# First attention block regrouped for the 32-column quarters of TensorE, with finer steps in the layers

**Trace summary.** The page is one execution under the profiler, slowest core; times in us unless marked ns, Lnnn a source line. Parts: engine busy times, 40 slices in busy tenths (PEclk is TensorE's granted clock), DMA queues, the critical chain, the costliest instruction groups (busy, mean ns, idle before and its releaser), DMA issues.

```text
span 1093.1 us, 22033 instructions
## 1 busy us (share of the span) xinstructions
PE 1001.0 (92%) x8344; PEld 749.4 (69%) x8344; DVE 815.3 (75%) x2204; ACT 721.1 (66%) x1978; POOL 626.0 (57%) x408
## 2 busy tenths in 40 slices
PE   5988999898999889998999988999899978999887
PEld 3975775567787557666788666667578855667566
DVE  5378789688657987787774878886875578877786
ACT  4436669867654567878864476788776455877783
POOL 5136857766433766678541485686642257675582
PEclk9999999999999999999999999999999998999999
DMA  6000000000000010000000100000000000010000
GB/s 183 2 1 21 25 6 10 21 11 11 1 16 11 20 25 12 11 11 11 16 7 1 30 10 21 11 20 12 10 1 21 1 1 21 1 31 1 11 21 20
DMA packets 16361, 18.45 MB, mean 17 GB/s; under 512 B 4437, under 2 KB 11393, under 8 KB 16257
## 3 DMA queue, kind: packets, MB, share of 16 engines
q1 hardware_dynamic: 16257, 17.06, 5.9%
HBM read 6.56 MB, written 2.10 MB: 8 GB/s over the span
## 4 chain that ended last, share of the span: by engine, by line
PE 55%; DVE 22%; ACT 17%; issue 3%; POOL 2%; DMA 1%; SPq 1%; POOLq 0%; ACTq 0%; DVEq 0%
ACT ta L466 9%; PE ps L866 8%; PE ps L878 8%; PE ps L798 6%; PE ps L1009 5%; PE ps L856 5%; PE ps L816 4%; PE ps L952 4%; DVE ta L678 3%; DVE nmax L685 2%; DVE tb L663 2%; PE ps L936 2%; DVE st L555 2%; DVE ss L669 2%; PE ps L1022 2%
## 5 line engine op out<-in xcount | busy, mean ns | idle before, releaser
L466 ACT ACTIVATE ta<-ps,nmax 128x128 f32<-128x128 f32 x512 | 180.4, 381 | 55.6 <-DVE nmax L685 55.2
L330 POOL TENSOR_TENSOR rstd<-arg,halfpow 128x2 f32<-128x2 f32 x96 | 73.0, 760 | 229.3 <-DVE arg L564 138.0
L361 POOL TENSOR_TENSOR ta<-ta,rsm 128x512 f32<-128x512 f32 x128 | 149.0, 1173 | 93.8 <-DVE rsm L690 93.5
L354 POOL TENSOR_TENSOR rn<-ss,halfpow 128x16 f32<-128x16 f32 x64 | 195.7, 3059 | 7.3 <-DVE ss L670 5.5
L878 PE MATMUL ps<-wqkv_s,xT 128*128 128x512 f32 x384 | 188.6, 618 | 8.0 <-DVE tb L663 5.4
L350 POOL TENSOR_TENSOR ta<-ta,tb 128x1024 f32<-128x1024 f32 x64 | 152.6, 2384 | 69.5 <-DVE tb L663 69.5
L866 PEld LDWEIGHTS ps<-vone,ta 128*128 128x128 f32 x1024 | 122.9, 194 | 16.9 <-ACT ta L416 9.5
L866 PE MATMUL ps<-vone,ta 128*128 128x65 f32 x1024 | 125.9, 275 | 4.3 <-ACT ta L416 4.2
L878 PEld LDWEIGHTS ps<-wqkv_s,xT 128*128 128x128 f32 x384 | 68.0, 194 | 70.3 <-issue 54.0
L798 PE MATMUL ps<-ident,ta 128*128 128x128 f32 x672 | 97.3, 281 | 20.2 <-DVE ta L678 17.7
L416 ACT ACTIVATE ta<-ps 128x512 f32<-128x512 f32 x128 | 71.7, 606 | 62.7 <-PE ps L856 62.6
(11 more groups left out here) (109 smaller groups left out, 2002.0 us busy)
## 6 DMA issues: line engine op xcount, KB each, us to landing
tb<-tb SPq DMA_DIRECT2D x64, 128.0 KB, 2.3
xin<-in_L_attn_x_dram SPq DMA_DIRECT2D x16, 128.0 KB, 2.1
out_dram<-x SPq DMA_DIRECT2D x16, 128.0 KB, 1.8
wqkv_s<-in_L_ffn_wqkv_dram SPq DMA_DIRECT2D x2, 768.0 KB, 8.0
w_raw<-in_L_ffn_w_dram SPq DMA_DIRECT2D x1, 682.0 KB
wo_s<-in_L_ffn_wo_dram SPq DMA_DIRECT2D x1, 512.0 KB, 9.7
wq_s<-in_L_attn_Wq_dram SPq DMA_DIRECT2D x1, 256.0 KB, 2.9
wout_s<-in_L_attn_Wout_dram SPq DMA_DIRECT2D x1, 256.0 KB, 3.4
```

The source lines that it names most:

```text
L354: pool.tensor_tensor(rn[s][:, t, :], ss[s][:, t, :], halfpow[:, 0:2 * HEADS], ALU.pow).then_inc(rn_ready[s], 1)
L361: pool.tensor_tensor(probs, probs, rsm[s][:, t, e, :].unsqueeze(2).broadcast_to([P, PAIRS, P]), ALU.mult).then_inc(pn_ready[s], 1)
L466: ins = act.activation(pb[s][:, t, e, c, :], BK[:, e, cols(c)], ACT.Exp, bias=nmax[s][:, t, e, c:c + 1], accum_out=psm[s][:, t, e, c:c + 1])
```

**Starting point.**

- time, median of 3 runs: 1094.53 us (1092.38 to 1095.14)
- the profiled execution: its own time, and its span: 1094.92 us, 1093.1 us
- mean granted TensorE clock: 0.984
- PE busy: 1001.0 us (92%), 8344 matmuls
- DVE busy: 815.3 us (75%)
- ACT busy: 721.1 us (66%)
- POOL busy: 626.0 us (57%)
- chain that ended last: PE 55%, DVE 22%, ACT 17%, issue 3%, POOL 2%

**Computes.**

```python
x = x + layernorm(attn(layernorm(x)))
x = x + layernorm(ffn(layernorm(x)))

def attn(x):                       # first block
    xn = layer_norm(x, norm_g)
    q = l2norm(heads(xn @ Wq) * 16) * 4           # (16, 8, 256, 64)
    k, v = split(xn @ Wkv)                        # (16, 256, 64), shared by the heads
    k = l2norm(k) * 4
    out = softmax(q @ k.T) @ v
    return layer_norm(out @ Wout, out_norm_g)

def ffn(x):
    for l in range(2):
        q, k, v = split(shift_token(x) @ wqkv[l])  # 8 heads each
        q, k = rotary_xpos(l2norm(q) * q_scale[l], l2norm(k) * k_scale[l])
        x = x + local_attention(q, k, v) @ wo[l]   # window 64, band mask of -max
        h = norm(shift_token(x)) @ w1[l] + b1[l]
        a, g = split(h)
        x = x + (a * gelu(g)) @ w2[l] + b2[l]
    return x
```

**Modification.**

1. First block, values: for four heads at a time the values are the held operand, 128 by 32 (half of the head's 64 columns), put into one of four 32-column quarters of the array by the head's number, and the probabilities are moved, 256 columns. A third pass with ones held gives the sums, each 32 times over. The result is already transposed: the old transposes of the divided heads are gone. In their place the sums are copied, transposed (2 of 128 by 128), inverted, spread over 32 columns by ScalarE, transposed back (2 more), and multiplied onto the heads. The output weights are loaded in another order.
2. Mask: two products of 128 by 128 by 512 columns become four with an identity of 64 by 64, one to each quadrant of the array; the scores of the first tile are made in 64 by 64 pieces, as those of the second were.
3. Finer steps: the query half and the key half of a tile are projected, squared, multiplied, summed and normed each by itself (512 elements in place of 1024).
4. Floors: `tensor_tensor(..., max)` with a constant becomes `tensor_reduce` with max over pairs (sum, floor).
5. All five strings in `TURNS` are others.

```diff
@@ TensorE, first block
+                def four_heads(g):
+                    pe.wait_ge(p_sb[s], p_sb.at(k, 4 * g + 3))
+                    for a in range(3):
+                        to = BK[:, 0, a * TOK:(a + 1) * TOK] if a < 2 else BK[:, 1, 0:TOK]
+                        for b in range(TILES):
+                            held = v1[s][:, b, 32 * a:32 * a + 32] if a < 2 else ones[:, :]
+                            for n in range(PAIRS):
+                                ins = pe.matmul(to[32 * n:32 * n + 32, :], held,
+                                                pa[s][:, n // 2, n % 2, b, :],
+                                                start=(b == 0), stop=(b == TILES - 1))
+                    ins.then_inc(ao_ps[s], 1)
...
-                        for e in range(2):
-                            yield
-                            pe.wait_ge(p_sb[s], p_sb.at(k, 2 * c + e))
+                        if c % 2:
+                            yield
+                            four_heads(c // 2)
+                            yield
+                            pe.wait_ge(su_sb[s], su_sb.at(k, 3 * (c // 2)))
                             for t in range(TILES):
-                                to = (2 * t + e) * P
-                                for b in range(TILES):
-                                    ins = pe.matmul(BK[:, 0, to:to + DH + 1],
-                                                    pa[s][:, c % 2, e, b, cols(t)],
-                                                    vone[s][:, b, :], start=(b == 0), stop=(b == TILES - 1))
-                        ins.then_inc(ao_ps[s], 1)
-                    yield
-                    pe.wait_ge(ao_sb[s], ao_sb.at(k, PAIRS - 1))
-                    for t in range(TILES):
-                        transposes(BK[:, 1 - t, :], o[s][:, t, :]).then_inc(oT_ps[s], 1)
+                                ins = pe.transpose(BK[:, 1, TOK + t * P:TOK + (t + 1) * P], sums[s][:, cols(t)],
+                                                   ident[:, :])
+                            ins.then_inc(ao_ps[s], 1)
+                            yield
+                            pe.wait_ge(su_sb[s], su_sb.at(k, 3 * (c // 2) + 2))
+                            for t in range(TILES):
+                                ins = pe.transpose(BK[:, 1, cols(t)], repeated[s][:, t, :, :].rearrange("p h n -> p (h n)"), ident[:, :])
+                            ins.then_inc(ao_ps[s], 1)
@@ ScalarE, first block
+                        if c % 2:
+                            yield
+                            act.wait_ge(ao_ps[s], ao_ps.at(k, 3 * (c // 2)))
+                            act.activation(sums[s], BK[:, 1, 0:TOK], copy).then_inc(su_sb[s], 1)
+                            act.activation(oT[s][:, c - 1:c + 1, :], BK[:, 0, :].rearrange("p (a n) -> p a n", a=2),
+                                           copy).then_inc(su_sb[s], 1)
+                            yield
+                            act.wait_ge(ao_sb[s], ao_sb.at(k, c - 1))
+                            act.activation(repeated[s], rsm[s][:, :, c // 2, :].unsqueeze(3).broadcast_to(
+                                [P, TILES, PAIRS, 32]), copy).then_inc(su_sb[s], 1)
-                    for t in range(TILES):
-                        yield
-                        act.wait_ge(oT_ps[s], oT_ps.at(k, t))
-                        act.activation(oT[s][:, :, cols(t)], BK[:, 1 - t, :].rearrange("p (c n) -> p c n", c=PAIRS),
-                                       copy).then_inc(oT_sb[s], 1)
@@ VectorE, first block
-                        link(dve.reciprocal(sums, head[:, :, :, DH]))
-                        dve.tensor_tensor(
-                            o[s][:, :, cols(c)].rearrange("p t (e d) -> p t e d", e=2), head[:, :, :, 0:DH],
-                            sums.unsqueeze(3).broadcast_to([P, TILES, 2, DH]), ALU.mult).then_inc(ao_sb[s], 1)
+                    for g in range(2):
+                        yield
+                        dve.wait_ge(ao_ps[s], ao_ps.at(k, 3 * g + 1))
+                        turned = BK[:, 1, TOK:2 * TOK].rearrange("p (t h n) -> p t h n", t=TILES, h=PAIRS)
+                        dve.reciprocal(rsm[s][:, :, g, :], turned[:, :, :, 0]).then_inc(ao_sb[s], 1)
+                        yield
+                        dve.wait_ge(ao_ps[s], ao_ps.at(k, 3 * g + 2))
+                        dve.wait_ge(su_sb[s], su_sb.at(k, 3 * g + 1))
+                        heads = oT[s][:, 2 * g:2 * g + 2, :]
+                        dve.tensor_tensor(heads, heads, BK[:, 1, 0:TOK].unsqueeze(1).broadcast_to([P, 2, TOK]),
+                                          ALU.mult).then_inc(ao_sb[s], 1)
@@ TensorE, layers
                         for e in range(2):
-                            pe.matmul(BK[:, e, :].rearrange("p (c n) -> p c n", c=PAIRS), identb[:, :],
-                                      maskb[:, t, :].unsqueeze(1).broadcast_to([P, PAIRS, P]),
-                                      start=True, stop=False)
+                            for w in range(2):
+                                first = 0 if t == 0 and w == 0 else 1
+                                pe.matmul(BK[half(w), e, :].rearrange("p (c n) -> p c n", c=PAIRS),
+                                          identw[half(e), :],
+                                          maskb[half(e), first, :].unsqueeze(1).broadcast_to([WINDOW, PAIRS, P]),
+                                          start=True, stop=False)
@@ VectorE, floors and halves in the layers
-                        link(dve.tensor_reduce(ss[s][:, t, :], by_head(sq[s][:, 0:2 * INNER]), AX_X, ALU.add))
-                        dve.tensor_tensor(ss[s][:, t, :], ss[s][:, t, :],
-                                          floor[:, HEADS:HEADS + 1].broadcast_to([P, 2 * HEADS]),
-                                          ALU.max).then_inc(ss_ready[s], 1)
+                    def squared_norms(t, part):
+                        here = slice(part * HEADS, (part + 1) * HEADS)
+                        sums = dve.tensor_reduce(ss[s][:, t, here, 0],
+                                                 by_head(sq[s][:, part * INNER:(part + 1) * INNER]), AX_X, ALU.add)
+                        if part == 0:
+                            sums.then_inc(own[s], 1)
+                            links[0] += 1
+                            return
+                        link(sums)
+                        dve.tensor_reduce(sm[s][:, t, :], ss[s][:, t, :, :], AX_X, ALU.max).then_inc(ss_ready[s], 1)
```

More of the change, by code:

```diff
@@ L55, in shape_constants @@
     rot = rot.reshape(TILES, P, 2, 2, DH).transpose(1, 0, 2, 3, 4)
-    i, j = np.arange(TOK).reshape(TILES, P, 1), np.arange(P).reshape(1, 1, P)
-    first_key = np.where(i < P, 0, i // WINDOW * WINDOW - WINDOW)
-    j = j + first_key
+    i, j = np.arange(P).reshape(2, WINDOW, 1), np.arange(P).reshape(1, 1, P)
     mask = np.where((i < j) | (i > j + WINDOW), NEG, 0.0).astype(np.float32)
+    mask = np.concatenate([mask, mask], axis=1)
     shift = np.zeros((P, P), np.float32)
@@ L105, in sandwich_kernel @@
         halfpow = sb("halfpow", [P, 2 * HEADS])
-        floor = sb("floor", [P, HEADS + 1])
+        ones = sb("ones", [P, P // 4])
         xin = per_stream(lambda s: sb(f"xin{s}", [P, TILES, DIM]))
@@ L141, in sandwich_kernel @@
         kvs = [b[:, 0, 0:TILES * 2 * DH].rearrange("p (t n) -> p t n", t=TILES) for b in tb]
-        vone = per_stream(lambda s: sb(f"vone{s}", [P, TILES, DH + 1]))
-        o = [b[:, 1, :].rearrange("p (t n) -> p t n", t=TILES) for b in tb]
+        v1 = per_stream(lambda s: sb(f"v1_{s}", [P, TILES, DH]))
         sq = tc
+        sums = [c[:, 0:TOK] for c in tc]
+        repeated = [c[:, TOK:2 * TOK].rearrange("p (t h n) -> p t h n", t=TILES, h=PAIRS) for c in tc]
         pT = [c[:, 0:2 * INNER].rearrange("p (e c n) -> p e c n", e=2, c=PAIRS) for c in tc]
@@ L215, in sandwich_kernel, with qkv_at, part_at @@
         hid_sb = Signal("hidden_ready", NCH * DEPTH)
[L218 to L222, removed]
+        def qkv_at(l, t, part):
+            return 3 + 6 * l + (4 + t if part == 2 else 2 * t + part)
+        def part_at(l, t, part):
+            return 2 * (l * TILES + t) + part
         def turned_at(l, t, part):
-            return 3 + 2 * (l * TILES + t) + part
+            return 3 + part_at(l, t, part)
         def score_at(l, t, e):
@@ L255, in _ @@
                 sp.dma_start(xin[s][:, :, :], x_v[s]).then_inc(s_ld[s], 16)
-            load(wout_s[:, :, :], Wout.rearrange("(c p) n -> p c n", p=P), s_lr)
+            for g in range(2):
+                for a in range(2):
+                    load(wout_s[:, g, a, :], Wout.rearrange("(g h a d) n -> g a h d n", g=2, h=PAIRS, a=2)[g, a], s_lr)
             load(outg[:, :], out_norm_g.partition_broadcast(P), s_lr)
@@ L347, in layer_attention @@
                         j = l * TILES + t
-                        yield
-                        pool.wait_ge(qk_t[s], qk_t.at(k, j))
```

(128 more changed lines are left out.)

180 lines of the change are left out of this document (94 added, 86 removed).

**After the run.** Change in run time: -5.0%.

The changed kernel takes 1039.66 us (median of 4 runs, 1038.38 to 1043.10), the one before 1094.84 us beside it: ratio 0.9501, 95% interval 0.947 to 0.9532. The profiled execution took 1038.38 us, its span is 1036.6 us, and the mean granted clock of TensorE is 0.988, against 0.984.

The account below looks back on a forecast made before the run. TensorE, busy 92% of the span, was taken to bound the kernel. Saving about 75 us in the first block and 20 us in the mask leaves about 905 us busy; with 115 us idle that gives 1020 us, range 985 to 1060 us.

Parts of the forecast that it names:

- Direction and cause: Whole kernel: less TensorE work makes it faster; chance 0.92 of faster by over 0.3%, 0.06 of slower.
- The quarters run side by side: First block's value products: four 32-column quarters run at once on TensorE, 0.26 us a group.
- the way to a slower kernel: First block: quarters do not overlap, 768 products cost 201 us, time about 1150 us; slower had chance 0.06.
- The size of the first block's saving: TensorE, first block: 143 us go, 50 us of products and 17 us of transposes come; saves about 75 us.
- the sum: The forecast's account of TensorE's time, falling to about 905 us of busy time.
- the term added: First block's new products on TensorE: 192 groups at 0.26 us, 50 us.
- The small transposes: First block on TensorE: 128 small transposes at 0.13 us add 17 us.
- The mask: Mask products on TensorE, 39.4 us before: in quadrants about half, saving 20 us.
- the first tile's scores: Scores of the first tile on TensorE: claimed to cost the same either way.
- The idle time: TensorE's waiting: put at 110 to 120 us, from more hand-overs and a less full TensorE.
- The other engines: VectorE stays near 800 us; ScalarE rises by some 35 us through the new copies.
- a split: VectorE's halved steps: each split has a fixed cost of about 40 ns (680 ns against 1281 ns).

**Why the prediction came out as it did.**

**Direction and cause: right.** The kernel became 55 us faster because TensorE has less to do. It bounds the kernel at 92% of the span, its busy time fell from 1001.0 to 951.4 us, and putting back its old products (the values, the mask and the first scores), with the old floors of VectorE, in the new steps and orders brought its busy time to 1001.1 us and the time to 1085.6 us, 0.8% under the kernel before. Of the 5.0%, 4.2% is therefore the work: the profiled span grew by 47.2 us, with 49.7 us more busy time on TensorE and 2.5 us less idle. Putting back one part at a time gave 2.6% (29 us) for the values of the first block, 1.2% (12 us) for the mask and the first scores, and 0.7% (7 to 8 us) for the floors; the sum of the three, 49 us, is near the 45 us of all together. Each of these differences is uncertain by about 5 us.

**The quarters run side by side: right.** The prediction took this from the 64 by 64 pieces, which cost 36 ns each where 64 by 128 ones cost 73 ns. It named as the way to a slower kernel that each quarter moves 128 rows of its own and that they might stand in line, at 1150 us. With all the products put into one quarter the kernel took 1287 us, and the group 342.6 us in place of the 98.5 us that it takes in the same order on four. So four quarters are worth 3.5 times, also where every one moves all 128 rows.

**The size of the first block's saving: wrong, and this is the step that failed.** The prediction counted 768 products from the source and priced four of them side by side at 0.26 us, 192 x 0.26 = 50 us in all. But the 0.26 us came from a group's busy time divided by its count of records, and in these traces a float32 product that isn't a transpose leaves two records. The trace has 1536 records for the 768 products, and they cost 95.2 us. The rows of before could have told: the source has 16 x 32 = 512 value products, the row shows 1024. The row that was taken off the sum, 125.9 us, was whole, while the term added was half its size. With the right count the term is 192 x 2 x 0.26 = 100 us, 5 us from the measured one. The small transposes, one record each, cost 25.2 us in place of 17 us: they come two at a time, 0.38 to 0.44 us from the start of a pair to its end, where the old ones, four to a tile, often came eight in a row (1.04 to 1.09 us) and cost 0.13 us each.

**The mask: in size not far off.** 13 us less in its own row where 20 us were forecast, and with 6.7 us from the first tile's scores, which were forecast at no change. In the time the two together are worth 12 us.

**The idle time: wrong, the other way.** It was put at 110 to 120 us and is 85 us. The forecast was 905 + 115 = 1020 us, the outcome is 951 + 85 = 1036 us. The two errors, 46 us too little work and 30 us too much waiting, partly cancel, which is why the range of 985 to 1060 us held: that was luck, as 951 us of work with the 115 us of waiting would have been 1066 us. The prediction expected more waiting because TensorE would be less full and there are more hand-overs, with finer steps and another order only working against it. The run with all the old work in the new steps and orders tells the two apart: there TensorE is idle 82.7 us, so the new steps and orders took 9.4 us off the 92.1 us of before, and the new work put only 2.5 us back. The two largest waits are 12.7 us for the exponentials of the layers and 12.2 us for the norming, against 7.8 and 17.7 us before.

**The other engines: near in size, in part by luck.** VectorE is busy 807 us where 800 us were forecast. But a split was priced at about 40 ns, from two different instructions (680 ns against half of 1281 ns, so 79 ns for a split into two), and the rows of the three split operations show 27.3 us for 192 splits, 142 ns each. What made up for it were the floors (28.6 us in the old rows, 11.9 us in the new) and the divisions of the first block (38.7 us, now 28.3 us), neither of which the prediction priced. ScalarE is busy 17 us more where 35 us were said.

**The floors: left out of the sum.** They are worth 7 to 8 us of the time. With the floors put back alone the kernel took 1046.7 us in place of 1039.7 us. The old maximum of two arrays took 176 ns as a median but up to 1306 ns, and each of the 30 slow ones of 64 ended 29 to 37 ns after a GpSimd operation over 128x512 elements with both inputs in SBUF did. The reduction over pairs took 185 to 190 ns always. The Trainium skill, page "SBUF — State Buffer", section "SBUF: two separate sides", says that a VectorE operation with two SBUF inputs and a GpSimd one that reads SBUF exclude each other for the whole instruction. The 30 slow instructions agree, and so does the reduction with its single input; the nine that took their usual 174 to 176 ns during a power of GpSimd, which has two SBUF inputs as well, don't, so the rule as put there does not cover every pair.

**What stays open.** The orders and the finer steps together are worth about 9 us (0.5 to 1.2%). They weren't separated, as an order fits one list of steps only. How much of it is the order and how much the steps is therefore not shown, and neither is whether the orders, made for the new work, cost the old work something.

**What to carry to other kernels.**

A price per product must have the same unit as the count it is multiplied with: divide a group's busy time by the products of the source, not by its records, and check one known line first. Where an engine fills 92% of the span, take work off that engine and count on nearly all of it: here putting 50 us of it back cost 47 us. For narrow held operands, moving the wide operand past four 32-column pieces in four quarters costs about as much as one full product of the same columns (4 x 62 = 248 ns a record here, against 0.26 us). And a small elementwise operation with two SBUF inputs, beside a GpSimd busy with large arrays, can be worth writing as a reduction: here 64 of them gave 7 to 8 us.

**What the runs showed of the hardware that was not expected.**

- Neighbouring records on the same quarter don't hold up the next quarter: with four of one quarter in a row the group took 98.5 us (one run) against 95.2 us with the quarters in turn, and in line in one quarter 342.6 us. Record by record, in a set of four heads of that run, four still start within 75 ns of each other and the next four 0.22 us later. The Trainium skill, page "TensorE: Matmul & The Clock Gate", section "The mechanism" of its part 3, has products in strict order of start and end. Were the next quarter held back until the last of four had begun, three of every four records would stand in line at 0.223 us, 257 us in all and not 98.5 us; the measurement decides against it, at least for runs of four.
- The Trainium skill, page "TensorE: Matmul & The Clock Gate", section "Measured speedup vs the span model", has three 32-column pieces side by side at 2.38 times; four have no row there, and here four are worth 3.5 times (342.6 us against 98.5 us).
- A single-input reduction of 32 elements (186 ns) stands in for a two-input maximum of 16 elements that costs 372 ns in the mean, with a median of 176 ns: a mean far over the median was the sign of a wait inside the instruction. In the run with the old floors 30 of the 64 were held up until a GpSimd operation over 128x512 elements had ended, none by a power.
